# Expert stage: transposes of a later tile's input rows move to the head of a step

### Which function is being tuned?

```python
logits = einsum('BSD,DE->BSE', x, router)             # 8 experts
weights, indices = top_k(softmax(logits), 2)
full_weights = sum(one_hot(indices) * softmax(weights)[..., None], axis=2)
act  = silu(einsum('BSD,EDF->BSEF', x, gating))       # F = 512
up   = einsum('BSD,EDF->BSEF', x, up_kernel)
down = einsum('BSEF,EFD->BSED', act * up, down_kernel)
out  = einsum('BSED,BSE->BSD', down, full_weights)
```

### What was edited?

In TensorE's program `rows_t(t + 2)` moves from behind `fused_t(t)` to the head of step t, ahead of `gate_up(t + 1)`, with the same move of `rows_t(2)` ahead of the loop. In VectorE's program `rows_out(t + 2)` moves ahead of `product(t + 1)`. The waits inside the functions are as before.

```diff
@@ VectorE
             def step(t, u, sent, arrived):
+                rows_out(t + 2, u % 2)
                 product(t + 1, (u + 1) % 2)
-                rows_out(t + 2, u % 2)
                 y_to_sbuf(t - 1, (u - 1) % UN, sent, arrived)
@@ TensorE
             gate_up(0, 0, e[0], early=True)
+            rows_t(2, 2, 16)
             gate_up(1, 1, e[1], early=True)
             fused_t(0, 0, first=True)
-            rows_t(2, 2, 16)
 
             def step(t, u, gate_e, down_e, arrived, early=False):
 
+                rows_t(t + 2, (u + 2) % UN, arrived)
                 gate_up(t + 1, (u + 1) % 2, gate_e)
                 fused_t(t, u % 2)
-                rows_t(t + 2, (u + 2) % UN, arrived)
                 down(t - 1, (u + 1) % 2, down_e, early=early)
```

### What did one profiled run look like?

How to read it: one execution, slowest core, us unless ns; L and a number is a source line. 1 busy time by engine, 2 the same in 40 slices (tenths; PEclk the granted TensorE clock), 3 DMA queues, 4 the chain that set the end, 5 groups by cost and what they waited for, 6 DMA issues and landing times.

```text
span 748.1 us, 12150 instructions
## 1 busy us (share of the span) xinstructions
PE 666.8 (89%) x3112; PEld 496.9 (66%) x3113; DVE 351.4 (47%) x956; ACT 221.5 (30%) x478; POOL 369.7 (49%) x501
## 2 busy tenths in 40 slices
PE   6799999889989997528999999999999999999950
PEld 3376666556665664427777877878787878787840
DVE  3476448835963588764334333333333333334320
ACT  2144533544453372622112121212121212121210
POOL 3113402483258135887666555555555555555540
PEclk9999999999999998658999999999999999999995
DMA  5329930150122011124545444444444444444337
GB/s 183 113 77 378 317 131 29 58 166 32 42 70 85 30 57 57 58 80 108 134 98 85 77 70 77 70 77 70 77 69 78 65 80 67 81 67 78 54 42 231
DMA packets 51553, 71.48 MB, mean 96 GB/s; under 512 B 6428, under 2 KB 42276, under 8 KB 51336
## 3 DMA queue, kind: packets, MB, share of 16 engines
q0 software_dynamic: 16704, 27.11, 20.7%
q1 hardware_dynamic: 34824, 44.07, 19.1%
HBM read 47.83 MB, written 27.52 MB: 101 GB/s over the span
## 4 chain that ended last, share of the span: by engine, by line
PE 62%; issue 15%; POOL 13%; DMA 3%; DVE 3%; ACT 1%; POOLq 0%; SPq 0%; DVEq 0%
PE sc L1449 28%; PE po L1469 8%; PE pmisc L1469 8%; POOL rows_hbm L486 5%; PE tp L1460 4%; PE sc L1268 3%; PE po L1283 3%; POOL h L507 2%; PE sc L1341 2%; PE tp L1436 2%; POOL h L508 2%; PE tp L1296 1%; POOL rstd L499 1%; DMA sum_hbm<-y_sb,place_i 1%; DMA work<-in_L_attn_x_dram 1%
## 5 line engine op out<-in xcount | busy, mean ns | idle before, releaser
L1449 PE MATMUL sc<-high,hinT 128*128 x568 | 199.0, 411 | 4.2 <-DVE fused L1163 2.1
L581 POOL DMA_INDIRECT sum_hbm<-y_sb,place_i x71 | 113.3, 1596 | 108.0 <-DVE y_sb L1174 82.7
L1163 DVE TENSOR_TENSOR fused<-act_sb,sc 128x512 f32<-128x512 f32 x71 | 48.8, 687 | 212.1 <-ACT act_sb L772 212.1
L1449 PEld LDWEIGHTS sc<-high,hinT 128*128 128x128 f32 x568 | 108.1, 190 | 50.3 <-issue 27.0
L772 ACT ACTIVATE act_sb<-sc 128x512 f32<-128x512 f32 x71 | 42.4, 598 | 301.1 <-PE sc L1449 301.1
L1449 PE MATMUL sc<-low,hinT 128*128 x284 | 113.5, 400 | 0.0
L569 POOL DMA_INDIRECT gb_rows<-gb_hbm,place_i x71 | 71.5, 1007 | 59.8 <-POOL place_i L564 57.7
L499 POOL TENSOR_TENSOR rstd<-veps,minus_half 128x1 f32<-128x1 f32 x32 | 17.7, 552 | 137.8 <-DVE veps L910 134.5
L486 POOL DMA_INDIRECT rows_hbm<-h_rows,slot_i x64 | 65.8, 1029 | 18.8 <-issue 15.8
L1268 PE MATMUL sc<-work 128*128 128x512 f32 (+3 forms) x192 | 69.2, 498 | 1.5 <-DVE work L947 1.5
L1283 PE MATMUL po<-work 128*128 128x256 f32 x288 | 68.3, 382 | 1.2 <-DVE x_h2T L904 1.2
(11 more groups left out here) (191 smaller groups left out, 946.5 us busy)
## 6 DMA issues: line engine op xcount, KB each, us to landing
hin<-rows_hbm SPq DMA_DIRECT2D x71, 129.5 KB, 2.1
work<-in_L_attn_x_dram SPq DMA_DIRECT2D x4, 1024.0 KB, 8.6
xr<-in_L_attn_x_dram SPq DMA_DIRECT2D x32, 128.0 KB, 2.4
sum_hbm<-x_h2T SPq DMA_DIRECT2D x32, 128.0 KB, 1.7
raw<-n_kernel_gating_EDF_dram SPq DMA_DIRECT2D x8, 512.0 KB, 5.3
raw<-L_ffn_kernel_up_EDF_dram SPq DMA_DIRECT2D x8, 512.0 KB, 6.3
down_sb<-ffn_kernel_down_EFD_dram SPq DMA_DIRECT2D x8, 512.0 KB, 7.9
work<-in_L_wmod_dram SPq DMA_DIRECT2D x1, 1536.0 KB, 10.5
```

What stands on the lines that cost most here:

```text
L581: pool.indirect_dma_start(out=sum_hbm[:, :], out_offset=bass.IndirectOffsetOnAxis(ap=place_i[:, n, 0:1], axis=0), in_=y_sb[:, n, :], in_of ...
L1163: dve.tensor_tensor(fused[:, par, :], act_sb[:, par, :], sc[1][:, par * F:(par + 1) * F], ALU.mult).then_inc(fused_made, 1)
L1449: mm = pe.matmul(sc[w][:, par * F:(par + 1) * F], hinT[:, par, x_low, c * P:(c + 1) * P], rhs, start=(c == 0 and not x_low and not w_low), ...
```

### How long did it take before?

| | before |
|---|---|
| median of 3 runs | 750.37 us |
| profiled execution, its own time | 749.86 us |
| its span in the profile | 748.1 us |
| TensorE matmuls busy | 666.8 us (89%) |
| TensorE weight loads busy | 496.9 us (66%) |
| VectorE busy | 351.4 us (47%) |
| ScalarE busy | 221.5 us (30%) |
| GpSimd busy | 369.7 us (49%) |
| matmuls busy, 400 to 715 us | 34.93 to 34.97 of each 35 us |
| VectorE busy, same stretch | 12.07 to 13.04 of each 35 us |
| GpSimd busy, same stretch | 18.50 to 20.14 of each 35 us |
| granted TensorE clock, same stretch | 1.00 |

### Faster or slower?

New time over old: 0.9825, so faster.

The changed kernel takes 737.07 us (median of 4 runs, 735.22 to 737.97), the kernel before 750.71 us beside it (749.16 to 751.59). The ratio is 0.9825 with a 95% interval of 0.9807 to 0.9843: faster by 1.7%, about 13 us.

What follows compares the result with a forecast made beforehand. TensorE was taken to set the pace of the expert stage, at 5.35 us a tile; 0.11 us a step over 68 steps, 7.5 us, gave 743 us, with 737.5 to 749.5 us in 8 cases of 10.

Steps and rivals of the forecast that it cites:

- The hole is the wait for the split: TensorE's weight loader idles 0.33 us a step ahead of gate and up; read as waiting for VectorE's split.
- The early split meets the wait: Split made a whole step before its gate and up products, so their wait should be met early.
- A third of the hole: Of 0.33 us idle ahead of gate and up, 0.11 us a step returns over 68 steps: 7.5 us.
- A loop head's register loads stay: Register loads where a loop round begins remain, one reason why not all of the 0.33 us comes back.
- The strongest way to the other side: Hole is TensorE's own issue and stays; transposes' waits at step head add 0.06 us, 4 us total: 754 us; slower 0.06.

### Why was the prediction right in direction and cause, and too small in size?

The main cause of the measured gain is that TensorE no longer waits for VectorE's split of the input rows ahead of the gate and up product. With VectorE's reordering alone, TensorE's program untouched, three steps of every four fell from 5.35 to 5.18 us and the kernel took 740.14 us against 750.33: about 10 of the 13 us.

**The hole is the wait for the split, although the profile calls it "issue": right, for three steps of four.** With the transposes moved alone, the wait moved with them, and there the profile named the subtract as its releaser, 0.44 us a step; the kernel got slower, 756.06 us. A copy that put the split off by 0.07 us made the step longer by 0.07 us. The "issue" of the kernel before has this reason: between the end of the subtract (566.93) and the weight load (567.07) the trace has a register operation of TensorE's queue, on the line of the gate and up matmuls, which take the expert's matrix by an address from a register:

```profile
L1449 PEldq FUSED_REGOPS  x4: 46/46/46, 567.0 to 567.7; - x4
```

It is that operation, not the weight load, that stood behind the split. The record of the operation in the trace names the semaphore that it waits for, the one that the subtract raises, and in all 43 ordinary steps from 400 to 710 us it starts 0.04 us after the subtract's end. The Trainium skill, "Perfetto Trace Analysis", section "Sequencer-only Instruction (DRAIN, etc)", says of an instruction that the engine's sequencer carries out by itself that the profile shows only its execution and not its wait for a semaphore. The trace agrees: 46 ns are shown, and nothing of the 0.30 us of idling.

**The early split meets the wait, and nothing else takes its place: right.** After the change the split ends over 3.5 us ahead of its use (551.55 against 555.32), the list of the weight loader's waits has no entry for gate and up, and the same small copy ahead of the split cost nothing (736.48 us).

**A third of the hole, 0.11 us a step, comes back: wrong, the mis-sized term.** The sum was 68 steps of 0.11 us, 7.5 us in all. An ordinary step gained 0.16 us, half of the 0.30 us that the weight loader had idled, and the step at the loop head 0.28 us; over a round 0.76 us, or 0.19 us a step, and 17 x 0.76 = 12.9 us. The size could have been read off the chain in order of time: gate and up with the hole took 2.96 us there, and twelve matmuls 0.23 us apart are 2.8 us.

**A loop head's register loads stay: wrong, the step that failed.** I took all holes for one wait with something on top at the loop head. There are two. At a loop head TensorE's program reads six expert numbers, one load of 0.82 us and six pairs of register operations, 0.16 us each by their records and some 0.3 us apart, and gate and up stand behind them in program order. Before the change both ended together: the register work at 561.4 us, the split at 561.47 (561.05 + 0.42).

```profile
L1427 PEldq SEQ_ASSERT  x6: 18/18/18, 559.8 to 561.4; - x6
```

```profile
561.05 0.42 DVE L1158 TENSOR_TENSOR hinT<-tp,hinT 128x256 fp32r<-128x256 f32 x1
...
561.72 0.19 PEld L1449 LDWEIGHTS sc<-high,hinT 128*128 128x128 f32 x1 [0.42 <-issue]
```

Taking away the wait for the split alone left the loop head at 5.47 us; reading one number instead of six on top of that brought it to 5.18 us (735.60 us). The change hides this work in another way, by TensorE's half, the earlier place of the input transposes: 0.25 us a round, 4.3 us over 17 rounds and 3.1 us by the medians (740.14 against 737.07). The transposes stand in front of gate and up now, and the register work starts 0.2 us sooner against the last down product; with the transposes first at the loop head alone only a part of it came (738.47 us). It starts sooner, as the traces show, because TensorE's program runs ahead of its weight loads by a count: in every trace the register load starts when 14 weight loads of the old round have still to start, and in the new order two of these are loads of gate and up, 0.23 us apart, and not transposes, 0.11 us apart. It is also done in 2.51 to 2.58 us where it took 2.65; the reason for that stays open.

**The strongest way to the other side, that the hole is TensorE's issue and the transposes' waits at the head add to it, for 754 us: did not come about.** No step after the change shows the hole. But moved alone, without VectorE's half, the transposes did make the kernel slower by 5.7 us, since they then wait for the last split, which must empty their buffer first.

### What carries over to other kernels?

On a nearly full engine, compare the length of the same piece of work in the chain in order of time with its matmuls laid end to end; the excess is what a removed wait can give back, and the idle time of the weight loader overstates it (0.30 us for 0.16 in an ordinary step here, 0.42 for 0.28 at a loop head). A hole put down to "issue" can be a wait held by a register operation: look for the instruction on another engine that ends shortly before the hole does (0.14 us here), and move that instruction alone to test it. When steps of a loop differ in length, ask for each length by itself, since a second cause can lie just under the first.

### What did the runs show of the hardware?

- The load that reads expert numbers into TensorE's registers took 0.82 us for six numbers and 0.30 us for one. The pair of register operations behind it for each number has 0.16 us of records, but six pairs started from 574.5 to 576.0 us, 0.3 us apart.
- TensorE's program ran ahead of its weight loads by a count: at each of the 14 loop heads behind 400 us, in all eight kernels, the register load started with 14 weight loads of the old round still to start. In time that was about 0.98 us ahead of the last down product or up to 1.23 us, by the kind of the loads.
- From the end of VectorE's subtract to the weight load behind it were 0.06 us where the load itself held the wait (the transposes, moved alone), and 0.14 us where a register operation ahead of it did (gate and up, before the change).
- A VectorE copy with a record of 0.165 us put off its successor by only about 0.07 us; its record is not what it adds.
